# Gated cross-attention block with a routed FFN: shared FFN by token pair, weights stationary

## What was changed

The shared FFN of a pair is computed in thirds of the hidden features with weights stationary (128x128) and the pair's 256 tokens moving. Its hidden features come out already turned, so the hidden transposes and their copies go; the low half is subtracted straight into the down product's stationary operand. The 64 features left over after 5 full blocks are put on both partition halves (gate and up in one block, then high and low in one). The down products of a tile are one run of 17. Pair tokens are turned at the end of the step before and copied by ScalarE. Expert weights come in eighths with three buffers. The down product has two buffers, and the pair steps are written out without loops; the slot steps keep theirs.

```diff
-QUARTERS = 4
-CHUNK = UNIT // QUARTERS
+EIGHTHS = 8
+CHUNK = UNIT // EIGHTHS
+STAGES = 3
...
 # TensorE
+            def pair_block(m, ps, at, stride):
+
+                for c in range(HC):
+                    for i, (a, b) in enumerate(PRODUCTS):
+                        mm = pe.matmul(ps, ws[:, b, at + c * stride:at + c * stride + P], ring[:, m % 2, :, a, c, :],
+                                       start=(c == 0 and i == 0), stop=(c == HC - 1 and i == 2))
+                return mm
...
+            def pair_down(m, t):
...
+                def chunk(j, first):
+                    for i, (a, b) in enumerate(PRODUCTS):
+                        mm = pe.matmul(d_ps[:, t, :], hid_t[:, a * FULL + j, cols],
+                                       ws[:, b, SDOWN + j * H:SDOWN + (j + 1) * H], start=(first and i == 0), stop=False)
...
+                for j in range(FULL - 1):
+                    chunk(j, j == 0)
+                pe.wait_ge(hidden_low, THIRDS * m + 3)
+                pe.wait_ge(half_low, m + 1)
+                chunk(FULL - 1, False)
...
+            def step(m):
+                third_gate(m, 0)
+                router_logits(m)
+                third_up(m, 0)
+                third_gate(m, 1)
+                router_ranks(m)
+                third_up(m, 1)
+                third_gate(m, 2)
+                third_up(m, 2)
+                if m + 2 < NPAIR:
+                    sims(m + 2)
+                turn_tokens(m + 1, 0)
+                pair_down(m, 0)
+                turn_tokens(m + 1, 1)
+                pair_down(m, 1)
...
 # VectorE
+            def step(m):
+                n = m + 1
                 attention_logits(n)
+                third_gate(m, 0)
                 attention_top(n)
...
+                route_choose(m)
+                third_hidden(m, 0)
...
+                attention_add(n)
+                third_gate(m, 1)
                 attention_var(n)
...
+                route_place(m)
+                third_hidden(m, 1)
                 attention_norm(n)
+                third_gate(m, 2)
+                third_hidden(m, 2)
+                if n < NPAIR - 1:
+                    attention_x_stats(n + 1)
+                half_low_half(m)
+                if n < NPAIR - 1:
+                    attention_stats(n + 1)
+                    attention_scale()
+                shared_out(m, 0)
+                shared_out(m, 1)
...
 # ScalarE
+            def step(m):
+                n, i = m + 1, EIGHTHS * m
+                split_eighth(i)
+                third_tanh(m, 0)
+                split_eighth(i + 1)
                 exp_sims(n)
+                third_high(m, 0)
+                exp_router(m)
+                split_eighth(i + 2)
+                third_tanh(m, 1)
+                if n < NPAIR - 1:
+                    columns(n + 1)
+                split_eighth(i + 3)
+                third_high(m, 1)
+                norm(n)
+                third_tanh(m, 2)
+                split_eighth(i + 4)
+                third_high(m, 2)
+                split_eighth(i + 5)
+                tokens_out(n, 0)
+                split_eighth(i + 6)
+                tokens_out(n, 1)
+                split_eighth(i + 7)
```

More of the change, by code:

```diff
@@ L17 @@
 UNIT = DOWN + FC * H
-QUARTERS = 4
-CHUNK = UNIT // QUARTERS
-SHARED_UNITS = 2
-SHARED_CHUNKS, EXPERT_CHUNKS = SHARED_UNITS * QUARTERS, E * QUARTERS
-NCHUNK = SHARED_CHUNKS + EXPERT_CHUNKS
+EIGHTHS = 8
+CHUNK = UNIT // EIGHTHS
+EXPERT_CHUNKS = E * EIGHTHS
+STAGES = 3
+PAIR = 2 * P
+THIRDS = 3
+FULL = FS // P
+HALF = FS - FULL * P
+BLOCK = 2 * HC * PAIR
+LAST_GATE = 2 * BLOCK
+LAST_MIX = LAST_GATE + HC * P
+LAST_UP = LAST_MIX + HC * P
+SDOWN = LAST_UP + HC * P
+SHARED = SDOWN + (FULL + 1) * H
+SHARED_CHUNKS = 8
+SCHUNK = SHARED // SHARED_CHUNKS
+SHARED_UNITS = NPAIR * THIRDS
 SLOT_TILES = (T * TOPK + E * (P - 1)) // P
@@ L346, in _ @@
             store_tokens(0)
[L347 to L350, removed]
+            for m in range(NPAIR):
+                step(m)
             sp.wait_ge(tables_ready, 1)
@@ L426, in scatter @@
                         in_=slot_entry[:, t, c, :], in_offset=None).then_inc(slots_scattered, 16)
[L428 to L448, removed]
-                    pool.wait_ge(cleared, 48)
[L451 to L456, removed]
-                root_x1(n)
[L458 to L461, removed]
+            def step(m):
+                n, i = m + 1, EIGHTHS * m
+                if m == 1:
+                    pool.wait_ge(cleared, 48)
+                if m:
+                    scatter(m - 1, 0)
+                eighth_low_half(i)
+                third_low_half(m, 0)
+                if m:
+                    scatter(m - 1, 1)
+                eighth_low_half(i + 1)
+                root_x1(n)
+                eighth_low_half(i + 2)
+                third_low_half(m, 1)
+                eighth_low_half(i + 3)
+                tokens_low_half(n)
+                third_low_half(m, 2)
+                eighth_low_half(i + 4)
+                eighth_low_half(i + 5)
+                if n < NPAIR - 1:
+                    root_sims(n + 1)
+                eighth_low_half(i + 6)
+                eighth_low_half(i + 7)
             root_sims(0)
             root_x1(0)
-            tokens_low_half(0, 0)
-            pair_steps(pool, step)
+            tokens_low_half(0)
+            root_sims(1)
+            for m in range(NPAIR - 1):
+                step(m)
             def gather(s, r):
@@ L603, in split_quarter, with load_eighth, split_eighth @@
+            def load_eighth(i):
+                act.dma_start(stage[:, i % STAGES, :], wsrc[i]).then_inc(eighth_loaded[i % STAGES], 16)
+            def split_eighth(i):
+                e, u = i // EIGHTHS, i % EIGHTHS
+                act.wait_ge(eighth_loaded[i % STAGES], 16 * (i // STAGES + 1))
+                if u == 0:
+                    if e == 1:
+                        act.wait_ge(shared_low_made, SHARED_CHUNKS + 1)
+                    if e == E - 2:
                         act.wait_ge(sims_ready, 2 * NPAIR)
@@ L628, in split_quarter @@
[L628 to L634 removed]
+                high = wr[:, e, 0, u * CHUNK:(u + 1) * CHUNK]
+                if e == E - 1:
+                    act.activation(high, stage[:, i % STAGES, :], ACT.Copy, scale=WSCALE).then_inc(eighth_high, 1)
+                else:
+                    act.activation(stage[:, i % STAGES, :], stage[:, i % STAGES, :], ACT.Copy, scale=WSCALE)\
+                       .then_inc(eighth_scaled, 1)
+                    act.wait_ge(eighth_scaled, i + 1)
+                    act.activation(high, stage[:, i % STAGES, :], ACT.Copy).then_inc(eighth_high, 1)
@@ new lines, in split_eighth, with third_tanh @@
+                if i and i + 2 < EXPERT_CHUNKS:
+                    if i - 1 >= EXPERT_CHUNKS - EIGHTHS:
+                        act.wait_ge(last_low_made, i - (EXPERT_CHUNKS - EIGHTHS))
+                    else:
+                        act.wait_ge(eighth_low, i)
+                    load_eighth(i + 2)
+            def third_tanh(m, k):
+                U = THIRDS * m + k
+                act.wait_ge(gate_ready, U + 1)
+                if U > 1:
+                    act.wait_ge(hidden_low, U - 1)
+                    if k == 1:
+                        act.wait_ge(half_low, m)
+                if k == 2:
+                    act.activation(up_half[:, :], g_ps[HALF:P, PAIR:2 * PAIR], ACT.Copy).then_inc(half_copied, 1)
+                    act.wait_ge(half_copied, m + 1)
+                act.activation(act_h[:, U % 2, :], g_ps[:, :], ACT.Tanh, scale=0.5 / WSCALE).then_inc(tanh_ready, 1)
@@ new lines, in third_high @@
+            def third_high(m, k):
+                U = THIRDS * m + k
+                act.wait_ge(hidden_ready, U + 1)
+                if k == 0 and m:
+                    act.wait_ge(down_ready, 2 * m)
+                if k < 2:
+                    act.activation(hid_t[:, 2 * k:2 * k + 2, :].rearrange("p c n -> p (c n)"), act_h[:, U % 2, :],
+                                   ACT.Copy).then_inc(hidden_high, 1)
+                else:
+                    act.activation(hid_t[0:HALF, 2 * FULL, :], act_h[0:HALF, U % 2, PAIR:2 * PAIR], ACT.Copy)
+                    act.activation(hid_t[:, FULL - 1, :], act_h[:, U % 2, 0:PAIR], ACT.Copy).then_inc(hidden_high, 1)
@@ L702, in _ @@
             exp_sims(0)
-            columns(1, 1)
+            columns(1)
             prep_keys(2)
@@ L707, in _ @@
                 shared_high(c)
-            norm(0, 0)
+            norm(0)
             prep_xkv(2)
@@ L713, in _ @@
             shared_high(6)
+            tokens_out(0, 0)
             shared_high(7)
-            for c in range(2):
-                act.dma_start(stage[:, c, :], wsrc[SHARED_CHUNKS + c]).then_inc(quarter_loaded[c], 16)
-            pair_steps(act, step)
-            U = first_unit(NPAIR)
-            mlp_act(U, 1)
-            split_quarter(NPAIR, 0)
-            mlp_tanh(U + 1, 0)
-            exp_router(NPAIR - 1)
```

(202 more changed lines are left out.)

611 lines of the change are left out of this document (227 added, 384 removed).

## The computation

```python
sim  = layernorm_gamma_beta(einsum(einsum(layernorm(x), kv), kv) * 512 ** -0.5)
x1   = x + tanh(g_xattn) * softmax(sim)
h    = layernorm(x1)
p, e = top_k(softmax(h @ gate_weight.T), 2)          # p normalised to sum 1
y    = sum over the two: p * (silu(h @ w_gate[e].T) * (h @ w_up[e].T)) @ w_down[e].T
y   += (silu(h @ sw_gate.T) * (h @ sw_up.T)) @ sw_down.T   # shared: 704 hidden
out  = x1 + tanh(g_ffn) * y
```

## Where the time went without the edit

| | |
|---|---|
| time, median of 3 runs | 586.16 us (584.67 to 589.8) |
| the profiled execution's span | 582.0 us |
| TensorE products busy | 504.0 us (87%), 3522 instructions |
| VectorE busy | 348.0 us (60%) |
| ScalarE busy | 188.1 us (32%) |
| GpSimd busy | 309.2 us (53%) |
| the chain that ended last | DMA 38%, VectorE 25%, TensorE 14%, issue 12% |

### Its profile

One profiled execution on the slowest core, in us unless ns is written; L12 is line 12 of the kernel. 1 busy time (PEld: TensorE's weight loads), 2 busy tenths in 40 slices (PEclk: granted clock), 3 DMA queues, 4 the chain that ended last, 5 costly groups with the idle time before them and its releaser, 6 DMA issues.

```text
span 582.0 us, 11876 instructions
## 1 busy us (share of the span) xinstructions
PE 504.0 (87%) x3522; PEld 304.7 (52%) x3523; DVE 348.0 (60%) x819; ACT 188.1 (32%) x333; POOL 309.2 (53%) x341
## 2 busy tenths in 40 slices
PE   3979788797988879897784999999999999999990
PEld 2445344454545445464442666666666666666650
DVE  2688968688586768878480444454454454454440
ACT  2565526446463555655220111111111111111110
POOL 1033665646657464676342365656556566566561
PEclk9989889899998989999997999999999999999995
DMA  7992447547454865545332155455445445445442
GB/s 261 414 339 75 134 127 149 187 58 231 95 125 163 143 190 84 189 88 189 71 93 73 40 87 94 73 80 94 78 77 90 85 75 88 89 72 89 91 73 37
DMA packets 35384, 71.14 MB, mean 122 GB/s; under 512 B 10592, under 2 KB 10848, under 8 KB 34848
## 3 DMA queue, kind: packets, MB, share of 16 engines
q0 software_dynamic: 9920, 21.01, 20.6%
q1 hardware_dynamic: 20688, 31.73, 16.7%
q10 hardware_dynamic: 4752, 18.09, 13.9%
HBM read 47.31 MB, written 23.50 MB: 122 GB/s over the span
## 4 chain that ended last, share of the span: by engine, by line
DMA 38%; DVE 25%; PE 14%; issue 12%; SPq 3%; ACT 2%; POOLq 1%; POOL 1%; another core or an unknown queue 1%; DVEq 0%; ACTq 0%
DMA out<-rows,add_rows 28%; DVE rows L1120 5%; DMA stage<-wsrc 5%; PE d_ps L1247 4%; PE g_ps L1223 3%; DMA meta<-meta_d 3%; PE u_ps L1223 2%; DVE wr L880 2%; DVE x_shift L898 2%; DMA meta_d<-slot_entry,slot_of 2%; SPq L341 2%; DVE act_t L811 1%; DVE act_h L802 1%; DVE act_h L805 1%
## 5 line engine op out<-in xcount | busy, mean ns | idle before, releaser
L811 DVE COPY act_t<-ht_ps 128x768 f16<-128x768 f16 x71 | 39.3, 554 | 101.6 <-PE ht_ps L1240 91.5
L520 POOL DMA_INDIRECT out<-rows,add_rows x39 | 62.6, 1605 | 66.0 <-DVE rows L1120 56.5
L1247 PE MATMUL d_ps<-ws,act_t 128*128 128x512 f16 x288 | 78.6, 425 | 15.9 <-DVE act_t L811 15.9
L642 ACT ACTIVATE act_hl<-act_h 128x352 f16<-128x352 f32 x71 | 35.2, 496 | 175.7 <-DVE act_h L805 175.7
L399 POOL TENSOR_TENSOR act_hl<-act_h,act_hl 128x352 f16<-128x352 f32 x71 | 62.0, 874 | 49.2 <-ACT act_hl L642 48.5
L1247 PE MATMUL d_ps<-wr,act_t 128*128 x351 | 82.1, 379 | 1.0 <-DVE act_t L811 1.0
L1223 PE MATMUL u_ps<-wr,slots_t 128*128 x468 | 82.6, 313 | 0.0
L394 POOL TENSOR_TENSOR wr<-stage,wr 128x1088 f32 (+1 forms) x28 | 63.1, 2254 | 33.2 <-ACT wr L632 33.1
L1223 PE MATMUL g_ps<-wr,slots_t 128*128 x468 | 76.2, 313 | 0.0
L637 ACT ACTIVATE act_h<-g_ps 128x352 f32<-128x352 f32 x71 | 32.5, 458 | 129.0 <-PE g_ps L1223 116.5
L1223 PE MATMUL g_ps<-ws,ring 128*128 128x352 f16 x384 | 64.5, 319 | 4.8 <-DVE act_h L805 4.8
(11 more groups left out here) (172 smaller groups left out, 673.4 us busy)
## 6 DMA issues: line engine op xcount, KB each, us to landing
stage<-wsrc ACTq DMA_DIRECT2D x32, 544.0 KB, 5.0
wr<-wsrc SPq DMA_DIRECT2D x4, 1088.0 KB, 15.5
wr<-xT SPq DMA_DIRECT2D x4, 1024.0 KB, 16.3
wr<-x SPq DMA_DIRECT2D x8, 512.0 KB, 4.8
x_d<-wr SPq DMA_DIRECT2D x16, 256.0 KB, 5.1
rows<-x_d SPq DMA_DIRECT2D x16, 256.0 KB
out<-rows SPq DMA_DIRECT2D x15, 256.0 KB, 3.6
hid_d<-wr SPq DMA_DIRECT2D x9, 256.0 KB, 4.4
```

Source lines behind the costliest of these rows:

```text
L520: pool.indirect_dma_start(out=out, out_offset=bass.IndirectOffsetOnAxis(add_rows[:, 1 - r:2 - r], 0), in_=rows[:, 1 - r, :], in_offset=Non ...
L642: act.activation(act_hl[:, p, 0, 0:F], act_h[:, p, :], ACT.Copy).then_inc(hidden_high, 1)
L811: dve.tensor_copy(act_t[:, p, :, :, :], ht_v).then_inc(hidden_left, 1)
L1247: mm = pe.matmul(d_ps[:, :], act_t[:, p, a, c, :], w[:, b, DOWN + c * H:DOWN + (c + 1) * H], start=(first and c == 0 and i == 0), stop=(la ...
```

## Measured

Slower: a run takes 4.2% more time than it did.

The kernel took 612.06 us (median of 4 runs, 609.09 to 613.1); the kernel before, run beside it, 586.79 us. The ratio is 1.042, with a 95% interval of 1.036 to 1.048: slower by 4.2%. The profiled execution's span went from 582.0 to 609.4 us.

A forecast was written before the change was run, and what follows sets the result against it. The prediction took TensorE and VectorE to wait for each other inside the pair, with a serial path added between pairs. It summed 586 - 10 (pairs) + 6 (first pair) - 12 (last pair) = 570 us, between 543 and 597.

The forecast's parts named there:

- VectorE sheds 4 of its 26 us a pair, TensorE's own work changes little: Pair stage: hidden transposes and VectorE's copies go; VectorE loses 4 of 26 us a pair, TensorE's own work shrinks little.
- the serial path adds up to 31 to 34 us, so a pair gains 1.5 us: From one pair's attention to the next: attention, norm, turn, down products take 31 to 34 us; 10 us gained over seven pairs.
- the slots would be computed 12 us earlier in the last pair: Last pair: it routes first, so the slot tables come about 12 us earlier.
- the first pair gives back 6 us: Start of the pair stage: the first pair, no longer a short one, gives back about 6 us.
- the strongest way to the other side: Pair stage: split pieces on ScalarE and output sums on VectorE stretch the path to 37 us; near 598 us; slower 0.17.

## Looking back

### Why the prediction was wrong

It forecast 570 us and the kernel took 612.06, against 586.79 before. The main cause of the loss is two waits that the change put side by side into the path from one pair's attention to the next: VectorE waits, before it may write a pair's slots, for the scatter of the pair before to land, and ScalarE holds back a tanh behind a weight load whose buffer GpSimd has not freed. With two tables of slots, and two of a pair's eight weight loads issued after the tanh and the token copy, the same kernel took 573.25 us, 0.990 of the kernel before in place of 1.042. Either alone hardly helped: two tables gave 1.033, the later loads 1.049. The scatter's landing runs on while VectorE waits for the tanh: without the wait for the tanh VectorE only came to the scatter sooner (its wait there grew from 1.80 to 5.92 us), and without the wait for the scatter the 4.5 us for the tanh stood.

- **Step: VectorE sheds 4 of its 26 us a pair, TensorE's own work changes little.** Right, and on the small side. VectorE is busy 20.2 us a pair after (60.68 in three pairs). Most of the tiny operations that had been slow are fast: the two-column one went from 1388 to 153 ns. That is more than half-size weight pieces explain, for GpSimd's subtraction went from 2248 to 1236 ns; at its new place the operation meets none.
- **Step: the serial path adds up to 31 to 34 us, so a pair gains 1.5 us.** This is the step that failed. The sum took VectorE's work, the norm, the turn and the down products; it had no term for what those engines wait for on GpSimd and on the transfers, 4.5 us for the tanh and 0.35 to 4.02 us for the scatter. Pairs took 36.1 us, 2 more than before. With both waits removed they took 31.8, inside the sum. From the second step to the start of the last pair that makes 190.0 us against 199.9 before, 9.9 less, where 10 were forecast over seven pairs; the change itself took 219.7, 19.8 more.
- **Step: the slots would be computed 12 us earlier in the last pair.** The wait for the scatter ate half of it: 10.44 us for that of the seventh pair, so this part went from 51.1 to 44.9 us, 6.2 less. With two tables it took 34.5, with both edits 37.3.
- **Step: the first pair gives back 6 us.** Mis-sized. The first pair's products begin 6.1 us later (44.67 against 38.60), and it takes 36.6 us where the short first step took 28.2: 14.5 us. With both waits removed it is 15.4 by the same count, so they are not its cause. What is, was not tested; its VectorE program also holds half of the shared weights' low parts.
- **Step: the strongest way to the other side, in-order queues that stretch the path to 37 us and the time to 598.** Near in size (36.1 us a pair measured) and half right in kind: the hold-up in ScalarE's queue was there, though it was a weight load behind the split pieces and not the pieces; no run shows the output sums holding up a pair, and the wait for the scatter was not named. The end was 14 us beyond 598 because the first and the last pair missed their terms as well, by 8.5 and 5.8 us.

The parts close: 14.5 (to the second pair) + 19.8 (pairs) - 6.2 (last pair) - 0.6 (slot stage, 264.2 to 263.6) = 27.5 us, and the spans differ by 609.4 - 582.0 = 27.4.

A lower granted clock is not the main cause, though it shows. After a wait of 4.66 us the third gate block ran at a granted clock of 0.63 (between the levels of 1.2 and 2.4 GHz) and took 4.41 us, the same 24 products elsewhere 2.78 at 1.00. TensorE then still waited 1.54 us for VectorE before its next block (0.44 to 3.01 us in the pairs from the second to the seventh), so this did not hold up the pair. With both waits removed a block of 12 products still ran at the lower level in most pairs (2.74 us, 1.48 at full clock), and a pair took 31.8 us all the same. What these slow blocks cost there was not separated.

### What to carry to other kernels

When work is moved earlier in one engine's order, list every semaphore that this engine waits for at the new place and ask when its sender gets there: a wait that was free at the end of a step can bind in its middle. A load that waits for a buffer holds up everything behind it in the queue that issues it, so issue it after what another engine is waiting for, or give it a free buffer. Two stalls that overlap hide each other: removing one can show next to nothing, and only the run without both shows what they cost.

### What the runs showed of the hardware

- The scatter of 128 rows of 8 bytes to HBM took 8.08 us from the start of its last issue to its landing in one pair of the changed kernel, 6.62 to 10.29 in the other pairs that waited for it, and 11.95 us in the last; a weight load of 272 KB took 3.9 us in the median. The Trainium skill's page "DMA: Bandwidth & Descriptors" (Anatomy of one DMA — SWDGE (gpsimd) path) gives about 2.0 us of fixed cost beside the bytes. These traces do not agree: for this small indirect store, landing took three to six times that. The DMA engines were busy for 0.56 of the time in these pairs; how much of the landing is waiting for other transfers was not tested.
- The two-column operation on VectorE took 1388 ns in the mean beside GpSimd's subtractions of 1088 columns (2248 ns each) and 153 ns where it met none. The Trainium skill's page "SBUF — State Buffer" (SBUF: two separate sides) says that a VectorE operation with two SBUF inputs, as this one, and a GpSimd operation that reads SBUF need a shared pair of ports, and that one fully blocks while the other holds it; the trace agrees in kind: at 234.59 us the operation began 0.58 us after such a subtraction (234.01 + 2.24 us), took 1.68 us and ended with it.
- Four scatter issues in a row held GpSimd from 186.34 to 191.33 us, 5.0 us, and the weight subtraction behind them began only then; ScalarE, whose next load waits for that subtraction's buffer, issued it 2.2 us after its own piece was done.
